# Selective scan: eight products with C as a copy and a diagonal table on TensorE, and six of the g inputs made by TensorE

**Profile.** How to read it: one execution, slowest core, us unless ns; L and a number is a source line. 1 busy time by engine, 2 the same in 40 slices (tenths; PEclk the granted TensorE clock), 3 DMA queues, 4 the chain that set the end, 5 groups by cost and what they waited for, 6 DMA issues and landing times. The chain is left out here.

```text
span 7974.6 us, 82976 instructions
## 1 busy us (share of the span) xinstructions
PE 6539.4 (82%) x27725; PEld 3974.6 (50%) x27762; DVE 5707.2 (72%) x4670; ACT 4472.4 (56%) x4663; POOL 4241.2 (53%) x1818
## 2 busy tenths in 40 slices
PE   8997777777777777777777777989778889799998
PEld 3434565555555555555655554434344434345554
DVE  5545999999999999999999996421399479303551
ACT  1116777777777777777777773201388345103550
POOL 0005999999989999998999993100000058100000
PEclk9998998889999898998989898999899989899999
DMA  2121111111111111111111113101311100122112
GB/s 85 61 74 42 56 59 56 58 59 59 57 56 59 56 57 60 60 56 56 61 53 61 58 56 135 63 21 42 42 32 30 44 4 0 41 71 67 46 41 75
DMA packets 192738, 432.98 MB, mean 54 GB/s; under 512 B 70635, under 2 KB 75243, under 8 KB 192188
## 3 DMA queue, kind: packets, MB, share of 16 engines
q1 hardware_dynamic: 192396, 428.64, 16.6%
HBM read 341.15 MB, written 87.43 MB: 54 GB/s over the span
## 5 line engine op out<-in xcount | busy, mean ns | idle before, releaser
L700 POOL TENSOR_TENSOR scan_g<-scan_b_row,scan_dtu 128x1024 f32<-128x1024 f32 x1536 | 3590.8, 2379 | 338.6 <-PE scan_states L475 325.3
L711 DVE TENSOR_TENSOR_SCAN scan_dA<-scan_dA,scan_g 128x1024 f32<-128x1024 f32 x768 | 1758.3, 2289 | 206.4 <-ACT scan_dA L636 203.6
L636 ACT ACTIVATE scan_dA<-scan_delta,scan_a_par 128x1024 f32<-128x1024 f32 x1536 | 1702.8, 1117 | 310.4 <-DVE scan_g L711 286.3
L711 DVE TENSOR_TENSOR_SCAN scan_g<-scan_dA,scan_g 128x1024 f32<-128x1024 f32 x768 | 1743.4, 2270 | 96.7 <-ACT scan_dA L636 96.7
L475 PE MATMUL scan_states<-scan_ident,scan_g 128*128 128x128 f32 x6144 | 974.2, 310 | 816.9 <-DVE scan_prod L717 805.8
L475 PEld LDWEIGHTS scan_states<-scan_ident,scan_g 128*128 128x128 f32 x6144 | 823.6, 162 | 1084.3 <-issue 1057.6
L475 PE MATMUL scan_states<-scan_ident,scan_back 128*128 128x128 f32 x6144 | 947.8, 305 | 168.4 <-ACT scan_back L597 164.8
L597 ACT ACTIVATE scan_back<-scan_dA 128x1024 f32<-128x1024 f32 x769 | 786.4, 1023 | 517.3 <-DVE scan_dA L711 514.7
L475 PEld LDWEIGHTS scan_states<-scan_ident,scan_back 128*128 128x128 f32 x6144 | 810.8, 158 | 407.4 <-ACT scan_back L597 298.8
L690 POOL TENSOR_TENSOR scan_dtu<-scan_delta,scan_xc 128x1024 f32<-128x1024 f32 x96 | 252.5, 2630 | 675.3 <-ACT scan_delta L594 670.6
L1500 DVE TENSOR_REDUCE att_top<-att_ps_s 128x1 f32<-128x1024 f32 x320 | 390.7, 1221 | 245.7 <-PE att_ps_s L1401 212.0
(11 more groups left out here) (196 smaller groups left out, 8469.3 us busy)
## 6 DMA issues: line engine op xcount, KB each, us to landing
scan_b_row<-xdbl_dram SPq DMA_DIRECT2D x384, 512.0 KB, 3.6
scan_xc<-xc_dram SPq DMA_DIRECT2D x25, 512.0 KB, 3.2
y_dram<-scan_yt SPq DMA_DIRECT2D x25, 512.0 KB, 5.5
z_dram<-pin_zt SPq DMA_DIRECT2D x24, 512.0 KB, 2.7
xc_dram<-pin_xc SPq DMA_DIRECT2D x24, 512.0 KB, 4.0
out_y<-y_dram SPq DMA_DIRECT2D x4, 3072.0 KB, 11.1
out_z<-z_dram SPq DMA_DIRECT2D x4, 3072.0 KB, 12.4
proj_o<-o SPq DMA_DIRECT2D x8, 1536.0 KB, 6.6
```

The costliest lines, as they stand in the source:

```text
L636: act.activation(dA[i % 2][:], delta[:, s, k], ACT.Exp, scale=a_par[:, s, k * NS + n:k * NS + n + 1]).then_inc(exp_ready, 1)
L700: pool.tensor_tensor(turned(unit) if k % 2 else plain(unit), plain(b_row[:, n % 2]), plain(dtu[:, k]), ALU.mult).then_inc(g_ready, 1)
L711: v.tensor_tensor_scan(x if k % 2 else y, x, y, 0.0, ALU.mult, ALU.add).then_inc(scanned, 1)
```

**Old kernel.**

| stretch of the trace | PE busy | DVE busy | ACT busy | POOL busy | granted PE clock | DMA share |
|---|---|---|---|---|---|---|
| 200 to 690 us (projection and convolution ahead of the scan) | 441.73 | 196.46 | 97.45 | 18.36 | 0.94 | 0.16 |
| 870 to 1044 us (one tile of the scan) | 133.33 | 162.79 | 134.59 | 160.47 | 0.90 | 0.18 |
| 2000 to 3000 us (inside the scan) | 762.16 | 936.22 | 766.26 | 917.95 | 0.90 | 0.17 |

**Task.**

```python
xc = silu(depthwise3x3(in_proj(groupnorm(x))))        # (b, 1536, 32, 32)
xs = four orders of xc                                # by rows, by columns, and both reversed
x_dbl = einsum('bkdl,cd->bkcl', xs, x_proj_weight)    # 48 step rows, 16 rows B, 16 rows C
delta = softplus(dt_projs_weight @ x_dbl[:48] + bias)
for n in range(16):                                   # per direction k
    h = exp(delta * A[n]) * h_previous + (delta * xs) * B[n]     # along the 1024 positions
    y += C[n] * h
y = y summed over the four directions, back in row order, + D * xs
```

**Patch.** Eight of the 16 products per tile (n = 6, 7, 9 to 14) leave VectorE: ScalarE copies states to prod, and a TensorE product with a table, whose 128x128 blocks hold C on the diagonal, transposes back and multiplies at once. For six units per tile (k = 2 of n = 7 to 12) TensorE makes g in the PSUM buffer dA[0], from the transposed delta x and a diagonal table of B, and ScalarE writes the exp of that unit to the g slot; delta x is transposed once per tile through states (PE at unit 20, ScalarE at unit 23). The 28 tables of 512 KB (14 per image) are zeroed in HBM during the projection stage, their diagonals filled by DMA from single values in the first tile of the scan, and all 14 of an image are loaded in each tile through two SBUF buffers. Two constants become bf16, yt shares a buffer with a softplus temporary, and some places in the schedule move.

```diff
+BY_TABLE = (6, 7, 9, 10, 11, 12, 13, 14)
+G_BY_TABLE = (7, 8, 9, 10, 11, 12)
+TABLES = len(BY_TABLE) + len(G_BY_TABLE)
...
+        blank = a.sb("blank", [P, BLANK])
...
+            sp.wait_ge(blanked, 1)
+            for i in range(tables.shape[0]):
+                sp.dma_start(tables[i].rearrange("p (r c) -> p r c", c=BLANK),
+                             blank[:].unsqueeze(1).to_broadcast([P, L // BLANK, BLANK])).then_inc(wiped, 16)
...
+            sp.wait_ge(wiped, 16 * tables.shape[0])
...
-    STEPS_AT = (3, 7, 11, 15)
+    STEPS_AT = (2, 6, 10, 14)
     RAW_AT = (6, 10, 14, 18)
     DECAY_AT = (8, 16, 24, 28)
-    PLUS_AT = (12, 20, 26, 34)
+    PLUS_AT = (12, 20, 26, 32)
     LOG_AT = (22, 22, 38, 38)
-    DELTA_AT = (26, 34, 42, 50)
+    DELTA_AT = (26, 35, 43, 51)
     ADD_AT = (18, 26, 34, 42)
-    SKIP_AT = 50
-    PRODUCTS_AT = {51: (0, 1), 52: (2, 3), 53: (4, 5), 54: (6, 7), 55: (8, 9), 56: (10,), 57: (11,), 58: (12,), 59: (13,),
-                   61: (14,)}
+    SKIP_AT = 51
+    PRODUCTS_AT = {51: (0, 1), 52: (2, 3), 53: (4, 5), 54: (6,), 55: (7, 8), 56: (9,), 57: (10,), 58: (11,), 59: (12,),
+                   60: (13,), 61: (14,)}
     EVACUATE_AT = 4
-    A_AT = 54
+    A_AT = 55
     DIAG_AT = 40
+    MADE = 2
+    FLIP_AT = 20
+    TURN_AT = 23
     USED = RING + 1
     ADDED = NS
+    def made(i):
+        return i % NK == MADE and i // NK in G_BY_TABLE
+    MADE_UNITS = len(G_BY_TABLE)
+    POOL_UNITS = U - MADE_UNITS
+    def pooled(i):
+        return sum(not made(m) for m in range(i + 1))
...
-        pick = a.sb("pick", [P, P])
-        ones = a.sb("ones", [P, HF])
+        pick = a.sb("pick", [P, P], BF16)
+        ones = a.sb("ones", [P, HF], BF16)
+        table = a.sb("table", [P, 2, L])
...
-        yt = a.sb("yt", [P, L])
+        dtu_t = a.sb("dtu_t", [P, L])
+        yt = t_u[:, NK - 1]
...
+            def fill_diagonal(b, i):
+                whole = tables[b * TABLES + i].rearrange("p c -> (p c)")
+                row = xdbl_dram[RK + (G_BY_TABLE + tuple(NS + n for n in BY_TABLE))[i], b, :]
+                sp.dma_start(bass.AP(whole.tensor, whole.offset, [[L + 1, P], [P, BLOCKS]]),
+                             bass.AP(row.tensor, row.offset, [[1, P], [P, BLOCKS]]),
+                             allow_slow_non_contiguous=True).then_inc(diagonals, 16)
+            def load_table(t, i):
+                if i >= 2 + MADE_UNITS:
+                    sp.wait_ge(p_done, t * NS + (BY_TABLE[i - 2 - MADE_UNITS] + 2 + ADDED))
+                elif i >= 2:
+                    sp.wait_ge(g_made, t * MADE_UNITS + (i - 2 + 1 + 1))
+                elif t:
+                    sp.wait_ge(p_done, (t - 1) * NS + (BY_TABLE[i - 2] + 2 + ADDED))
+                sp.dma_start(table[:, i % 2], tables[place(t)[0] * TABLES + i]).then_inc(table_loaded[i % 2], 16)
...
-                    sp.wait_ge(g_ready, U * t + NK * n + NK + 1)
+                    sp.wait_ge(g_ready, POOL_UNITS * t + pooled(NK * n + NK - 1) + 1)
                     if t * NS + n + 2 < TILES * NS:
                         load_b(t * NS + n + 2)
-                    if n == 3:
+                    if t == 0 and n == 0:
+                        for b in range(NB):
+                            for i in range(TABLES):
+                                fill_diagonal(b, i)
+                    if n == 4:
+                        if t == 0:
+                            sp.wait_ge(diagonals, 16 * NB * TABLES)
+                        for i in range(2):
+                            load_table(t, i)
+                    if n in G_BY_TABLE[1:]:
+                        load_table(t, G_BY_TABLE.index(n) + 1)
+                    if n == 2:
                         sp.wait_ge(y_evac, t + 1)
-                        sp.dma_start(y_dram[t], yt[:]).then_inc(y_stored, 16)
+                        sp.dma_start(y_dram[t], yt).then_inc(y_stored, 16)
                         if t:
                             sp.wait_ge(exp_ready, U * t)
                         load_a(t + 1)
@@ -457,8 +529,10 @@
                         sp.wait_ge(skipped, t + 1 + 1)
                         sp.wait_ge(dtu_ready, NK * t + NK)
                         load_channels(t + 2)
+                for i in range(1 + MADE_UNITS, TABLES):
+                    load_table(t, i)
...
+            def multiply(n, t):
+                i = MADE_UNITS + BY_TABLE.index(n)
+                pe.wait_ge(table_loaded[i % 2], t * (8 * TABLES) + 16 * (i // 2 + 1))
+                for m in range(BLOCKS):
+                    mm = pe.matmul(ysum[:, m * P:(m + 1) * P], prod[:, n % PR, m * P:(m + 1) * P],
+                                   table[:, i % 2, m * P:(m + 1) * P], start=False, stop=False, skip_group_check=True)
+                mm.then_inc(p_done, 1)
+            def make_g(n, t):
+                i = G_BY_TABLE.index(n)
+                pe.wait_ge(table_loaded[i % 2], t * (8 * TABLES) + 16 * (i // 2 + 1))
+                for m in range(BLOCKS):
+                    mm = pe.matmul(dA[0][:, m * P:(m + 1) * P], dtu_t[:, m * P:(m + 1) * P],
+                                   table[:, i % 2, m * P:(m + 1) * P], start=True, stop=True, skip_group_check=True)
+                mm.then_inc(g_made, 1)
...
+                        if k == 0 and n in G_BY_TABLE:
+                            pe.wait_ge(scanned, t * U + (i + 1 + RING))
+                            make_g(n, t)
                         if k == 0:
                             pe.wait_ge(c_done, t * NS + (n + 1))
+                        if i == FLIP_AT:
+                            pe.wait_ge(dtu_ready, t * NK + (MADE + 1))
+                            flipped(states, dtu[:, MADE], True, True).then_inc(dtu_flipped, 1)
+                            pe.wait_ge(dtu_turned, t + 1)
...
-                            add_product(m, False)
+                            if m in BY_TABLE:
+                                multiply(m, t)
+                            else:
+                                add_product(m, False)
...
-                        act.wait_ge(scanned, t * U + (i - 1 + RING))
+                        if made(i):
+                            act.wait_ge(h_used, t * U + (i + 1 + USED - RING))
+                        else:
+                            act.wait_ge(scanned, t * U + (i - 1 + RING))
                         if k % 2:
                             act.wait_ge(h_used, t * U + (i - 2 - 2 * HC + 1 + USED))
                             turn_back((i - 2) // 2, i - 2)
                             act.wait_ge(turned_back, t * (U // 2) + (i // 2 + RING // 2))
-                        act.activation(dA[i % 2][:], delta[:, s, k], ACT.Exp,
+                        act.activation(g[:, i % RING] if made(i) else dA[i % 2][:], delta[:, s, k], ACT.Exp,
                                        scale=a_par[:, s, k * NS + n:k * NS + n + 1]).then_inc(exp_ready, 1)
+                        if i == TURN_AT:
+                            act.wait_ge(dtu_flipped, t + 1)
+                            act.wait_ge(g_made, t * MADE_UNITS + 1)
+                            act.activation(dtu_t[:], states[:], ACT.Identity).then_inc(dtu_turned, 1)
+                        if k == 1 and n - 1 in BY_TABLE:
+                            act.wait_ge(h_used, t * U + (NK * n + USED))
+                            act.wait_ge(p_done, t * NS + (slot_freed(n - 1) + 2 + ADDED))
+                            act.activation(prod[:, (n - 1) % PR], states[:], ACT.Identity).then_inc(c_done, 1)
                         if i == EVACUATE_AT:
                             act.wait_ge(p_done, t * NS + (ADDED + 1))
                             act.wait_ge(y_stored, t * 16 + 16)
...
+                                if k_next == NK - 1:
+                                    act.wait_ge(y_stored, t * 16 + 32)
...
+                            if made(i):
+                                continue
...
-            def recur(i, k, u):
-                v.wait_ge(exp_ready, u + 1)
-                v.wait_ge(g_ready, u + 1 + 1)
+            def recur(i, k, t):
+                v.wait_ge(exp_ready, t * U + (i + 1))
+                if made(i):
+                    v.wait_ge(g_made, t * MADE_UNITS + (G_BY_TABLE.index(i // NK) + 1 + 1))
+                    x, y = g[:, i % RING, L - 1::-1], dA[i % 2][:, L - 1::-1]
+                    v.tensor_tensor_scan(x, x, y, 0.0, ALU.mult, ALU.add).then_inc(scanned, 1)
+                    return
+                v.wait_ge(g_ready, t * POOL_UNITS + (pooled(i) + 1))
                 x, y = dA[i % 2][:], g[:, i % RING]
                 if k >= 2:
...
-                            recur(i, k, t * U + i)
-                            if k == 1:
+                            recur(i, k, t)
+                            if k == 1 and n - 1 not in BY_TABLE:
```

(73 more changed lines are left out.)

**After the run.** The kernel now needs 5.8% more time.

The kernel takes 8442.9 us after the change (median, 8438.05 to 8448.9), against 7976.55 us before (median of four runs): 1.0582 times as long, 95% interval 1.0564 to 1.06. Some 466 us were lost. The profiled execution took 8440.46 us, its span 8438.7 us.

A forecast was written before the change was run, and what follows sets the result against it. The prediction took the scan to be bound by VectorE. From 7978 us it took 140 for about 6 us gained in each of 24 tiles and added 60 for making the tables: about 7900 us, between 7730 and 8090.

The forecast's parts named there:

- The saving: VectorE in the scan: eight products of 1.21 us leave it, 9.7 us per tile.
- The added work: Per tile of the scan: ScalarE's 135 us become 144, and TensorE gets some 14 us on its 133.
- The new waits: In-order work of TensorE and ScalarE in the scan: 4 us per tile, leaving a gain of about 6 us.
- reloads of late tables: Table loads during a tile: late tables are reloaded at 3.6 us each, counted within the 4 us of waits.
- strongest case for a loss: Waits on states and late g eat 9.7 us per tile, diagonals hold the first tile 150 us: near 8120 us; slower 0.35.
- The turning of delta x: Scan units 20 to 23: TensorE holds states until ScalarE comes, counted within the 4 us of waits per tile.
- Making the tables: Zeroing the tables and filling their diagonals: 60 us lost in all, 15 and 45.
- The zeroing of 28 tables: 28 writes of 512 KB, about 100 us, mostly behind TensorE's work: 15 us counted as lost.
- The diagonals: 28,672 single values by DMA, up to 200 us, first tile waits at n = 4: 45 us counted as lost.

**Why the prediction was wrong.**

The prediction was 7900 us, between 7730 and 8090, a gain of about 1%; the time was 8442.9 us against 7976.55 before, 466 us lost.

**The saving was right.** It took 9.7 us of products per tile off VectorE, from eight instructions of 1.21 us. VectorE's busy time per tile did fall by 10.3 us, from 163.0 to 152.7. The added work was forecast well too: TensorE's busy time per tile rose from 133 to 147 us (14 us forecast) and ScalarE's from 134 to 142 (9 forecast), by the traces without the first tile.

**The new waits were mis-sized, and this is the step that failed.** The prediction named the order of TensorE's work, the transposing (turning) of delta x through the single states buffer and the reloads of late tables, and put all of them together at 4 us per tile, worked out from no row. They are 29 us: VectorE's idle time grew from 11.1 to 39.9 us per tile. Its strongest case for a loss, 8120 us, still let them cost no more than the 9.7 us saved.

**Main cause: tables asked for too late.** About half of the loss (240 of 466 us) comes from table loads requested too late, above all from one load per tile. SyncE issues its DMA requests in program order, and the request for the second table of the products (n = 7) stands behind its wait for GpSimd's last g of the tile. TensorE is ready for that table 2.5 us before the request, stands 7.9 us until it has landed, takes 3.78 us instead of 1.95 for the product after it, at half its granted clock (0.50 instead of 1.00), and the work behind it in its order is late as well; ScalarE, which now copies the states, waits 13.3 us for TensorE, with the next exp behind the copy; VectorE waits 13.0 us for that exp. With nothing changed but the requests for three tables moved one or two states earlier, the kernel takes 8201.9 us, and without any late loads at all 8198.4 us. The prediction counted the duration of a load, 3.6 us (measured 3.5 in the median, 5.3 for this one), and neither when it would be asked for nor what a wait does to TensorE's clock.

**The rest, in the order of its size.** The turning of delta x costs 126 us: left out (the g that it serves are then zero), on top of two other repairs, it takes the kernel from 8146.85 to 8020.5 us. The prediction saw that TensorE would hold states until ScalarE came, but not that ScalarE has two logarithms and a table load of 1.28 us ahead of that copy, nor that TensorE, after 4.1 us of standing, would come back at half its clock, nor that the pile behind it would reach VectorE. A softplus instruction of ScalarE (1 + exp), which the change moves two units earlier in its order, runs into a sum that TensorE has not finished: put back, on top of the earlier requests, it returns 55 us (8201.9 to 8146.85 us). Nobody would look for that in the idea of the change; the prediction passed over the moved places of the schedule altogether. These three repairs were made one on top of the other, so their sizes hold in that order alone.

**Without the three, the change still gains nothing.** With all three removed, the kernel takes 8020.5 us and a tile 174.6 us, against 174.1 before: the 10.3 us saved are eaten by 10.8 us of small waits, of VectorE for ScalarE and TensorE at n = 7, 8, 11 to 13 and 15. The likely reason, which no run took apart, is in ScalarE's place: VectorE's own product could be late without holding up an exp, and the copy by ScalarE stands between two exps. Whether another schedule would remove these waits is open. The remaining 44 us over the kernel before lie mostly in the first tile, which is 28 us longer than the others (202.6 against 174.6 us) while the diagonals are filled.

**Making the tables was over-counted.** The prediction took 60 us for it, 15 for zeroing them and 45 for their diagonals. The zeroing of 28 tables during the projection shows no loss: GpSimd's first g of the scan starts at 646.3 us, and at 647.5 us before. The diagonals cost about 27 us in the first tile: SyncE issues them from 683 to 727 us, and the next row of B waits behind them. GpSimd waits for that row, and VectorE for GpSimd:

```profile
735.59 25.58 POOL L820 TENSOR_TENSOR scan_g<-scan_b_row,scan_dtu 128x1024 f32<-128x1024 f32 x11 [34.24 <-DMA scan_b_row<-xdbl_dram]
...
737.96 2.29 DVE L836 TENSOR_TENSOR_SCAN scan_g<-scan_dA,scan_g 128x1024 f32<-128x1024 f32 x1 [27.63 <-POOL scan_g L820]
```

With the products alone, and so 16 diagonals instead of 28, the first tile is only 5 us longer than the others (185.3 against 180.5).

**What the trace before could have told.** It showed VectorE busy for 936 of 1000 us and ScalarE for 766, from which moving 9 us per tile from one to the other looks safe. But VectorE's waits before were already mostly for ScalarE's exp (47.4 of 64 us), so whatever comes to stand ahead of an exp in ScalarE's order can reach VectorE. The Trainium skill, in "Perfetto Trace Analysis", section "Optimizing Scalar/DVE Operations", says that offloading some work from a saturated VectorE to ScalarE may make sense. Here it did not pay: even with the three costs above removed, VectorE's busy time was 10 us lower per tile and the tile took 174.6 us against 174.1. No run moved work to ScalarE alone, without the tables.

**What to carry to other kernels.**

Where engines work in fixed order and each waits for the next, cost a change by where each new instruction and each new request stands in its engine's order and what stands behind it, not by the busy time it adds. A load of 3.5 us cost about nothing when it was asked for early (8201.9 us with the late loads, 8198.4 without) and 10 us per tile behind an unrelated wait; so for each new load, look up which wait comes just before its request, and when that ends. A wait of TensorE can cost more than its length, since the work after it ran at half the granted clock (a product took 3.78 us instead of 1.95). Moving work off the fullest engine gained nothing here, where part of it went to the engine that the fullest one waits for.

**What the hardware showed that was not expected.**

A VectorE tensor_scalar of 128x128 values (the diagonal of D, once per tile) takes 2283 ns before and 286 ns after, with nothing of it changed. With the eight table products alone, so that GpSimd makes all g, it takes 2282 ns, and with the six g alone 286 ns. Before, it ends as GpSimd's instruction ends:

```profile
2540.03 4.68 POOL L700 TENSOR_TENSOR scan_g<-scan_b_row,scan_dtu 128x1024 f32<-128x1024 f32 x2 [0.47 <-PE scan_states L475]
...
2542.51 2.28 DVE L762 TENSOR_SCALAR scan_d_diag<-scan_ident,scan_d_sum 128x128 f32<-128x128 f32 x1
```

2540.03 + 4.68 is 2544.71 us, 2542.51 + 2.28 is 2544.79 us. After the change, the small copy just before it is the one held, until 2173.92 us, and GpSimd's three instructions end at 2173.90 us:

```profile
2166.86 7.04 POOL L820 TENSOR_TENSOR scan_g<-scan_b_row,scan_dtu 128x1024 f32<-128x1024 f32 x3 [5.60 <-PE scan_states L549]
...
2172.96 0.96 DVE L879 COPY scan_c_last<-scan_ct 128x8 f32<-128x8 f32 x1
2173.83 0.14 DVE L880 TENSOR_REDUCE scan_d_sum<-scan_bd 128x1 f32<-128x4 f32 x1
2174.01 0.29 DVE L882 TENSOR_SCALAR scan_d_diag<-scan_ident,scan_d_sum 128x128 f32<-128x128 f32 x1
```

So these two VectorE instructions wait for a running GpSimd instruction to end, and the profile counts the wait as busy time. The scans and products, which each read one operand from PSUM, keep their times however busy GpSimd is (a scan takes 2.27 to 2.29 us with GpSimd busy for 918 of 1000 us before, and for 757 after). The Trainium skill, in "SBUF — State Buffer", section "SBUF: two separate sides", states such a lock: a GpSimd instruction and a VectorE instruction in a two-port performance mode, or with two SBUF inputs, cannot hold the shared port pair together; whichever starts first keeps it for its whole length, and the other blocks. The trace agrees, with some 2 us of each tile before; in which mode the two instructions ran it does not show. After the change 2.0 us came off the tensor_scalar and 0.6 us onto the copy, so some 1.4 of the 10.3 us that VectorE's busy time lost were this wait, not the products.

At the full granted clock TensorE takes 1.95 us for eight 128x128 float32 products with a table (the trace records each as two matmuls), and 1.04 us for eight transposes by the identity; about what the prediction took from the trace before (1.88 and 1.09 us).
